# Expert stage in 256-row tiles loaded by a transposing DMA, and routed rows placed by VectorE

## What was changed

In the expert stage a tile has 256 rows, and every expert gets at least two. A transposing DMA brings a tile's rows as columns, so that TensorE does not transpose and nothing is copied out of PSUM; VectorE copies the columns to the matmuls' operand. The matmuls' PSUM has a bank for each of the four parts of the hidden layer. On TensorE the second layer of a tile stands among the first layer's matmuls of the next tile. The second factor's bias and scale are folded into one VectorE operation, silu works on two parts at once, and both parts of its split are VectorE's. The words are loaded by a DMA of their own. The scatters have one semaphore for each of the two buffers.

In the attention part TensorE sums ranks with the offsets of earlier tiles of the batch in them, VectorE works out the slots, and GpSimd only notes the words and scatters. The second scatter of a batch rewrites the gate words. The last three batches are scattered one step earlier, and the steps end one sooner.

```diff
-FT = 512
+FT = 256
+MIN_TILES = 2
+FILL = MIN_TILES * FT
...
-FIRST_STEP, LAST_STEP = -1, B + 2
+FIRST_STEP, LAST_STEP = -1, B + 1
+PROMPT = B - 3
...
+            def scatter(b, j):
+                if j == 0:
+                    pool.wait_ge(s_placed, b + 1)
+                if j:
+                    words = rows[b % 3][:, :, 2 * D:ROW]
+                    pool.wait_ge(s_scat[b % 3], 128 * (b // 3) + 64)
+                    nc.gpsimd.tensor_copy(words[:, :, M_GATE:M_GATE + 2].bitcast(F32)[:, :, 0],
+                                          words[:, :, M_SECOND:M_SECOND + 2].bitcast(F32)[:, :, 0])
                     pool.drain()
...
-                if exists(i - 3):
+                if exists(i - 3) and i - 3 < PROMPT:
                     scatter(i - 3, 1)
+                if exists(i - 2) and i - 2 >= PROMPT:
+                    for j in range(TOPK):
+                        scatter(i - 2, j)
...
+            def place(b):
+                bank, _, full = job("R", b, 0)
+                runs = keep["runs"]
+                dve.wait_ge(s_full[bank], full)
+                dve.drain()
+                nc.vector.tensor_tensor(pos[:], p_sh[:, bank, 0:NT * NE].rearrange("p (t e) -> p t e", t=NT),
+                                        runs[:, None, :].to_broadcast([P, NT, NE]), ALU.add)
+                dve.drain()
+                nc.vector.tensor_tensor(runs[:], p_sh[:, bank, NT * NE:NT * NE + NE], runs[:], ALU.add).then_inc(s_free[bank], 1)
+                for j in range(TOPK):
+                    nc.vector.tensor_tensor(picked[:, j], one[j][:], pos[:], ALU.mult)
+                dve.drain()
+                wait(dve, s_scat[b % 3], 128 * (b // 3))
+                nc.vector.tensor_reduce(out=slot[:], in_=picked[:], axis=AX.X, op=ALU.add)
+                dve.drain()
+                nc.vector.tensor_copy(slots[b % 3][:], slot[:]).then_inc(s_placed, 1)
...
-        p_h = pb("p_h", [P, 2, 2, FT])
-        p_y = pb("p_y", [P, 2, 2, D])
-        p_t = pb("p_t", [P, 2, NC, FT], F16)
+        p_h = pb("p_h", [P, KC, 2, FT])
+        p_y = pb("p_y", [P, NB, D])
...
+            def load(at, g):
+                after(sp, s_tc, g)
+                sp.dma_start(opener[:], io["routed"][bass.ds(at, 1), 0:2]).then_inc(s_rows, 16)
+                sp.dma_start_transpose(columns[:].rearrange("p a c f -> p (a c) f"), io["routed"][bass.ds(at, FT), 0:2 * D]).then_inc(s_rows, 16)
...
             def body(e, p, before):            # tensor
+                hidden(e, p, 0)
+                hidden(e, p, 1)
+                if p is not None:
+                    result(before, p, 0)
+                hidden(e, p, 2)
+                hidden(e, p, 3)
+                if p is not None:
+                    for m in range(1, KC):
+                        result(before, p, m)
...
             def body(e, p, at):                # scalar
+                first_factor(e, g, 0)
+                first_factor(e, g, 1)
+                if p is not None:
+                    load_words(at, p)
+                silu(g, 0)
+                first_factor(e, g, 2)
+                first_factor(e, g, 3)
+                silu(g, 1)
+                if p is not None:
+                    weighted(p)
...
+            def copy_columns(g):
+                dve.wait_ge(s_rows, 32 * g + 32)
+                after(dve, s_h, KC * g)
+                nc.vector.tensor_copy(xt[:], columns[:].bitcast(F16)).then_inc(s_tc, 1)
...
             def body(e, p, before):            # vector
+                product(e, g, 0)
+                product(e, g, 1)
+                product(e, g, 2)
+                copy_columns(g + 1)
+                product(e, g, 3)
+                split(e, g, p, 0)
+                if p is not None:
+                    take_result(before, p)
+                split(e, g, p, 1)
...
                 for b in range(NB):            # gpsimd
+                    pool.wait_ge(s_yw, NB * g + b + 1)
+                    nc.gpsimd.tensor_tensor(tick[:, b:b + 1], tick[:, NB:NB + 1], tick[:, NB:NB + 1], ALU.add).then_inc(s_tick, 1)
                     nc.gpsimd.indirect_dma_start(out=io["out"].rearrange("b s d -> (b s) d"), out_offset=bass.IndirectOffsetOnAxis(
+                        ap=tokens[:, b, :].bitcast(I32), axis=0), in_=yw[:, b, :], in_offset=None,
+                        bounds_check=TOKENS - 1, oob_is_err=False, compute_op=ALU.add).then_inc(s_sc[b], 16)
```

More of the change, by code:

```diff
@@ L31 @@
 NE, HID, TOPK = 8, 512, 2
-FT = 512
+FT = 256
 NB = FT // P
+MIN_TILES = 2
+FILL = MIN_TILES * FT
+FILL_ROWS = 512
+FILLS = FILL // FILL_ROWS
 KC = HID // P
 TOKENS = B * S
-REGION = TOKENS + FT
-META = 8
-M_TOKEN, M_GATES, M_FIRST = 0, 2, 6
+REGION = TOKENS + FILL
+META = 6
+M_TOKEN, M_GATE, M_SECOND = 0, 2, 4
+USED = 4
 ROW = 2 * D + META
@@ L76, in wait, with after @@
     eng.wait_ge(sem, value)
-def wait_on_tick(nc, pool, tick, column, sem, value):
+def after(eng, sem, value):
     if isinstance(value, int) and value <= 0:
         return
-    pool.wait_ge(sem, value)
-    nc.gpsimd.tensor_tensor(tick[:, column:column + 1], tick[:, NB:NB + 1], tick[:, NB:NB + 1], ALU.add)
+    eng.wait_ge(sem, value)
 LEAD_BATCHES = 2
-FIRST_STEP, LAST_STEP = -1, B + 2
+FIRST_STEP, LAST_STEP = -1, B + 1
+PROMPT = B - 3
 JOB_SLOTS = {0: ("V", 1, 0), 1: ("V", 1, 1), 2: ("T", 3, 0), 3: ("T", 3, 1), 4: ("D", -1, 0), 5: ("D", -1, 1), 6: ("QK", 3, 0),
@@ L156, in stored_expert @@
     return (i - 1) // 2 if i % 2 and 0 <= (i - 1) // 2 < NE else None
-T_COUNT, T_FIRST, T_FILL = range(3)
+T_COUNT, T_FIRST, T_FILL, T_LAST = range(4)
 def fill(nc, sp, io, kept, e, s_fill):
     at = sp.value_load(kept["table"][0:1, T_FILL, e:e + 1], min_val=e * REGION, max_val=e * REGION + TOKENS)
-    sp.dma_start(io["routed"][bass.ds(at, FT), :].rearrange("(p b) r -> p b r", p=P), kept["fill_rows"][:]).then_inc(s_fill, 16)
+    for part in range(FILLS):
+        sp.dma_start(io["routed"][bass.ds(at + part * FILL_ROWS, FILL_ROWS), :].rearrange("(p b) r -> p b r", p=P), kept["fill_rows"][:]).then_inc(s_fill, 16)
 def build_setup(nc, io, keep):
@@ L507, in build_attention @@
         one = [sb(f"one{j}", [P, NT, NE]) for j in range(TOPK)]
-        pick, pick2, pos = sb("pick", [P, NT, NE]), sb("pick2", [P, NT, NE]), sb("pos", [P, NT, NE])
+        pick, pos = sb("pick", [P, NT, NE]), sb("pos", [P, NT, NE])
+        picked, slot = sb("picked", [P, TOPK, NT, NE]), sb("slot", [P, TOPK, NT])
         chosen = sb("chosen", [P, NT, NE], BF16)
         slots = [sb(f"slots{p}", [P, TOPK, NT], I32) for p in range(3)]
-        slot = sb("slot", [P, NT])
-        ranks, first = sb("ranks", [P, 2, NT, NE]), [sb(f"first{j}", [P, NT]) for j in range(TOPK)]
+        first = [sb(f"first{j}", [P, NT]) for j in range(TOPK)]
         qs, ks, v, mx = keep["qs"], keep["ks"], keep["v"], keep["mx"]
@@ L687, in place @@
                 pool.drain()
[L688 to L694, removed]
@@ L695, in place @@
                 nc.gpsimd.tensor_scalar(keep["token"][:], keep["token"][:], float(S), 0.0, ALU.add, ALU.add)
                 pool.drain()
-                for j in range(TOPK):
-                    nc.gpsimd.tensor_tensor(pick2[:], one[j][:], pos[:], ALU.mult)
-                    pool.drain()
[L700 to L705, removed]
@@ L756, in _ @@
                 if exists(i - 2):
-                    place(i - 2)
+                    note(i - 2)
                 if exists(i):
@@ L1087, in expert_tables @@
                     dve.drain()
+                nc.vector.tensor_scalar(table[:, T_LAST, :], first_f[:, 1:NE + 1], -1.0, None, ALU.add)
                 nc.vector.tensor_copy(table[:, T_FIRST, :], first_f[:, 0:NE]).then_inc(s_tab, 1)
@@ L1156, in _ @@
                             logits(i - 1)
+                    if exists(i - 2) and n == 8:
+                        place(i - 2)
                     if split_expert(i) is not None:
@@ L1293, in rank @@
                 flat = chosen[:].rearrange("p t e -> p (t e)")
-                nc.tensor.matmul(p_sh[:, bank, 0:NT * NE], keep["before_bf"][:], flat, start=True, stop=True)
-                nc.tensor.matmul(p_sh[:, bank, NT * NE:2 * NT * NE], keep["ones_bf"][:], flat, start=True, stop=True).then_inc(s_full[bank], 1)
+                for t in range(NT):
+                    nc.tensor.matmul(p_sh[:, bank, NT * NE:NT * NE + NE], keep["ones_bf"][:], chosen[:, t, :], start=(t == 0), stop=(t == NT - 1))
+                for shift in range(1, NT):
+                    nc.tensor.matmul(p_sh[:, bank, NE * shift:NE * NT], keep["ones_bf"][:], flat[:, 0:NE * (NT - shift)], start=(shift == 1), stop=False,
+                                     skip_group_check=True)
+                nc.tensor.matmul(p_sh[:, bank, 0:NT * NE], keep["before_bf"][:], flat, start=False, stop=True,
+                                 skip_group_check=True).then_inc(s_full[bank], 1)
             for b in range(LEAD_BATCHES):
@@ L1384, in build_experts @@
```

(206 more changed lines are left out.)

118 lines of the change are left out of this document (35 added, 83 removed).

## What the kernel has to compute

```python
x = x + attention(layernorm(x))          # band of half width w // 2
X = layernorm(x)
gating = softmax(X @ Wg + bg)            # 8 experts
top_k_indices = argsort(gating)[..., -2:]
h1 = einsum('bsd,edh->bseh', X, W1) + b1  # 256 -> 512
h3 = einsum('bsd,edh->bseh', X, W3) + b3
h = silu(h1 * h3)
expert_outputs = einsum('bseh,eho->bseo', h, W2) + b2  # 512 -> 256
mixed = sum(topk_w * take(expert_outputs, top_k_indices))
out = x + mixed @ Wf + bf
```

## The kernel as it stood

| | |
|---|---|
| time, median of 3 runs (lowest to highest) | 1587.94 us (1583.54 to 1592.65) |
| profiled execution, its time / span of the profile | 1594.56 / 1592.8 us |
| busy, of the span: TensorE / VectorE / ScalarE / GpSimd | 1353.8 / 1004.4 / 915.3 / 744.1 us |
| 60 to 640 us (attention): TensorE / VectorE / GpSimd busy, clock | 468.1 / 367.6 / 267.2 of 580 us, 0.87 |
| 930 to 960 us: TensorE busy, clock | 0.0 of 30 us, 0.50 |
| first transposes of the expert stage begin on TensorE | 960.66 us |
| 1180 to 1560 us (experts): TensorE / VectorE / ScalarE / GpSimd busy, clock | 379.6 / 265.8 / 249.5 / 177.9 of 380 us, 1.00 |
| 16 transposes of one tile at 1313 us: TensorE busy | 1.06 us |
| second-layer matmuls at 1311 us: start to start | 0.11 us |

### Profiler output for the unedited kernel

The page is one execution under the profiler, slowest core; times in us unless marked ns, Lnnn a source line. Parts: engine busy times, 40 slices in busy tenths (PEclk is TensorE's granted clock), DMA queues, the critical chain, the costliest instruction groups (busy, mean ns, idle before and its releaser), DMA issues. The chain is left out here.

```text
span 1592.8 us, 44444 instructions
## 1 busy us (share of the span) xinstructions
PE 1353.8 (85%) x17368; PEld 831.5 (52%) x17368; DVE 1004.4 (63%) x2063; ACT 915.3 (57%) x1403; POOL 744.1 (47%) x977
## 2 busy tenths in 40 slices
PE   6667888888888788888888608999999999999997
PEld 5534454545545455445554404656656566565664
DVE  4225667776667767677565424667667677776765
ACT  1344766656665556755545205776666666666665
POOL 2021324646475455754546561344453544535445
PEclk9867999989989889898885658999999999999999
DMA  6455453645536446453632223354343543534233
GB/s 124 156 147 137 116 149 102 178 120 155 153 105 181 117 129 179 119 161 96 180 89 82 94 81 107 53 125 107 69 97 56 125 100 66 116 49 73 49 68 46
DMA packets 148766, 177.40 MB, mean 111 GB/s; under 512 B 37488, under 2 KB 120944, under 8 KB 148608
## 3 DMA queue, kind: packets, MB, share of 16 engines
q1 hardware_dynamic: 107968, 118.77, 27.4%
q0 software_dynamic: 27456, 33.85, 12.6%
q10 hardware_dynamic: 13184, 22.56, 4.7%
HBM read 86.41 MB, written 91.05 MB: 111 GB/s over the span
## 5 line engine op out<-in xcount | busy, mean ns | idle before, releaser
L988 DVE TENSOR_REDUCE mx<-p_max 128x4 f32<-128x736 f32 (+1 forms) x256 | 219.3, 856 | 206.9 <-PE p_max L1228 206.2
L814 ACT ACTIVATE probs<-p_exp,unscale 128x736 f32<-128x736 f32 (+1 forms) x256 | 210.2, 821 | 200.0 <-PE p_exp L1228 197.6
L1599 POOL DMA_INDIRECT out<-yw,meta x148 | 239.7, 1620 | 37.4 <-issue 37.4
L85 POOL TENSOR_TENSOR tick<-tick 128x1 f32<-128x1 f32 x148 | 100.7, 680 | 319.2 <-ACT yw L1532 319.2
L1517 ACT ACTIVATE t<-p_h,b,undo 128x512 f32<-128x512 f32 x148 | 114.9, 776 | 99.8 <-PE p_h L1468 97.3
L1573 DVE TENSOR_SCALAR t<-p_h,undo,b 128x512 f32<-128x512 f32 x148 | 119.5, 808 | 81.3 <-PE p_h L1468 81.3
L1221 PE MATMUL p_max<-mask,ident_bf 64*64 64x368 bf16 (+1 forms) x1024 | 93.6, 355 | 88.8 <-DVE mx L988 87.9
L1566 DVE SCALAR_TENSOR_TENSOR h_lo<-hf,h_scale,h_hi 128x512 f16<-128x512 f32 x148 | 111.2, 751 | 70.8 <-ACT h_hi L1526 70.8
L1468 PE MATMUL p_h<-xt_hi,w_hi 128*128 128x512 f16 x496 | 147.6, 379 | 1.0 <-issue 0.5
L1468 PE MATMUL p_h<-xt_hi,w_lo 128*128 128x512 f16 x496 | 147.6, 379 | 0.0
L1468 PE MATMUL p_h<-xt_lo,w_hi 128*128 128x512 f16 x496 | 147.6, 379 | 0.0
(11 more groups left out here) (251 smaller groups left out, 2975.4 us busy)
## 6 DMA issues: line engine op xcount, KB each, us to landing
tile_rows<-routed SPq DMA_DIRECT2D x38, 520.0 KB, 3.7
qk_dram<-qk_hi SPq DMA_DIRECT2D x128, 128.0 KB
qs<-qk_dram SPq DMA_DIRECT2D x64, 192.0 KB, 4.8
ks<-qk_dram SPq DMA_DIRECT2D x64, 192.0 KB, 5.6
x_in<-in_x SPq DMA_DIRECT2D x16, 512.0 KB, 4.3
qk_dram<-qk_lo SPq DMA_DIRECT2D x64, 128.0 KB
w_mat<-in_W ACTq DMA_DIRECT2D x16, 512.0 KB, 5.3
out<-x_sb SPq DMA_DIRECT2D x16, 512.0 KB
```

What stands on the lines that cost most here:

```text
L814: nc.scalar.activation(probs[r % 3][:, :, 0:hi - lo].rearrange("p (e s) w -> p e s w", e=2), p_exp[:, :, 0:2 * WIN].rearrange("p e (s w) - ...
L988: nc.vector.tensor_reduce(out=maxes, in_=p_max[:, :, 0:2 * WIN].rearrange("p e (s w) -> p e s w", s=2)[:, :, :, 0:hi - lo], axis=AX.X, op= ...
L1599: nc.gpsimd.indirect_dma_start(out=io["out"].rearrange("b s d -> (b s) d"), out_offset=bass.IndirectOffsetOnAxis(ap=meta[:, b, M_TOKEN:M_T ...
```

## Measured

New time over old: 0.9513, so faster.

| | before | after |
|---|---|---|
| median, lowest to highest of 10 runs | 1590.3 us, 1583.54 to 1610.03 | 1513.28 us, 1507.27 to 1520.03 |
| ratio, 95% interval | | 0.9513, 0.948 to 0.9547 |
| profiled execution, time / span | 1594.56 / 1592.8 us | 1515.64 / 1513.9 us |
| first TensorE work of the expert stage | 960.66 us | 958.21 us |
| from there to the end of the span | 632.1 us | 555.7 us |

A forecast was written before the change was run, and what follows sets the result against it. The prediction took TensorE to bound the kernel once routing is done. Its terms, expert stage 48 us and transition 13 us saved, 4 us given back, summed as 1588 - 48 - 13 + 4 = 1531; it predicted 1530 us, range 1487 to 1610.

The forecast's parts named there:

- TensorE bounds the stage, and its work falls from 614 to 538 us: Expert stage: TensorE is the limit; 16.6 us a large tile, 7.8 a small one; TensorE alone would save 75 us.
- 69 tiles: Expert stage: estimated number of 256-row tiles, at least 64 needed, in place of 37 tiles of 512 rows.
- 8.2 us a tile: Expert stage: time taken for a small tile, over TensorE's 7.8 us; 69 x 8.2 + 18 = 584 us.
- The feared wait for a scatter: Expert stage, scatter loop: two scatters cost 4.6 us, plus landing, before their buffer is free.
- the stage's saving: Expert stage: 584 us after the change, saving 48.
- The transposing load must land within some 7 us: Expert stage, one column buffer: at 10 us or more each tile waits, 708 us, so 1655; slower by over 0.5%: 0.19.
- 13 us saved in the transition: Before the expert stage: last batches placed by VectorE, not GpSimd, and scattered a step earlier; about 13 us saved.
- 4 us given back by the placement on VectorE: Attention rounds: the placement's small VectorE operations give back about 4 us.
- the stage's fixed part: Expert stage: the 18 us added to the tiles' time in 69 x 8.2 + 18 = 584.

## Looking back

### Why the prediction was nearly right, and what was mis-sized

The main cause of the gain is that TensorE, which bounds the expert stage before and after, executes less. Tiles of 256 rows hold 17,408 rows where tiles of 512 held 18,944, and a DMA transposes what TensorE transposed before. 37 tiles of 16.49 us became 68 of 7.86 us: 76 of the 77 us, of which 49 are the three large tiles fewer and 26 the shorter work on the same rows. With the tile counts rounded back to 74 small tiles the kernel took 1557.8 us instead of 1513.3; with the transposes put back on TensorE 1552.7 us; with both 1605.6 us, which is over the 1587.6 us of the kernel before in the same series.

Point by point:

- *TensorE bounds the stage, and its work falls from 614 to 538 us.* Right: 610 to 534, measured as tiles times duration. (614 less 538 is 76, where the prediction has 75, and its price of 0.11 to 0.12 us for a second-layer matmul gives 16.7 to 17.2 us for a large tile, not 16.6; the tile measured 16.49.) I estimated 69 tiles, there were 68, worth 8 us.
- *8.2 us a tile, because ScalarE, VectorE and the scatter loop have half the time.* This is the step that failed in size. The tile took 7.86 us, TensorE's sum of 7.8 and nothing beside it: 0.34 x 68 = 23 us. In a tile GpSimd still idled 3.66 us. The feared wait for a scatter that must land before its buffer is free did occur, but in 480 us only once for long: ScalarE waited 5.4 us for it and TensorE then stood idle for 2.7 us. Spread over all tiles that is 0.04 us a tile and not 0.4. With one tile more forecast than there was, the stage's saving was forecast as 48 us and was 76.
- *The transposing load must land within some 7 us; at 10 us the kernel would take 1655.* It did not happen. The copy that needs the columns was released by TensorE in the steady state; ahead of the first tile, with nothing else to wait for, the load was issued at 953.80 us and the copy started at 957.72, under 4 us later. TensorE waited for the copied columns once between 1000 and 1480 us, 2.7 us, and that was the late scatter of the point before. The prediction's 1655 us also lay outside its own range, which ended at 1610.
- *13 us saved in the transition, because the last batches are placed by VectorE and scattered a step earlier.* Right: from the last work of the attention part to the first of the expert stage the traces have 14 us less.
- *4 us given back by the placement on VectorE.* Probably too little: the attention work ended 7 us later on average in four traces with the new routing than in two with the old, though the four alone spread over 7 us. VectorE's six instructions of placement took 1.1 us in one batch (702.18 to 703.30 us in the trace of after), so up to 18 us for 16 batches if none of it were hidden; which part of the 7 us is theirs, and which comes from the prompt scatters and their waits, was not separated. With the whole routing undone the kernel took 1517.9 us: a net gain of 5 to 7 us where 9 were forecast, too small for the runs to tell from none.
- *The new order of work.* The prediction gave it no gain of its own, and nothing measured speaks for one: with as many rows as before and the transposes on TensorE the new kernel's ratio to the old one was 1.0118 (1.0029 to 1.0206). It may be what keeps TensorE fed at 256 rows; whether the old order could have done so was not tried.

The forecast change was 48 + 13 - 4 = 57 us off, the measured one is 77. Of the 20 us between them the stage has 28 too few (31 from the tile's time and number, less 3 because the stage's fixed part was 21 us and not 18); the routing half went the other way by 6.5, since in the two profiles its stage starts only 2.5 us sooner where 9 were forecast; and the two profiled spans lie 2 us further apart than the medians. With the median of before at 1590.3 us instead of 1587.94 after more runs, the forecast of 1530 us stands 17 above the measured 1513.3, inside the range.

### What to carry to other kernels

Where one engine is busy 99% or more of a stage, count what it executes, filling included: 8 experts with partly filled last tiles cost 2,560 extra rows at a tile of 512 and 1,024 at 256, and a filling row costs as much as a real one. A smaller tile keeps that gain only if the other engines fit the shorter tile; add up each one's instructions for a tile. Here all stayed under TensorE, and TensorE's sum without a surcharge gave the tile's time, 7.86 us and, with the transposes put back on TensorE, 8.31. What it missed were stalls at single places, near the loads of the next expert's weights: 3 us in 480 in one kernel and 9 to 10 in two others. Where an engine waits for its neighbour, follow the wait back to its start: TensorE's wait for the columns began with a scatter. Work started earlier on one queue at a transition may push back what stands behind it (likely here, but not separated), so measure both sides of the transition.

### What the runs showed of the hardware

- The transposing load of 256 x 512 two-byte elements (256 KB) took 3.9, 3.3 and 3.3 us from issue to first use at the stage's start in three kernels (953.80 to 957.72 us in after). Plain loads took 2.7 and 5.1 us for the same 256 KB in the two kernels with the transposes on TensorE, and 3.8 us for 520 KB in the kernel before. In the steady state the transposing load's issue alone took 1.23 us of the queue's time, where the one-row load ahead of it took 0.22 us. The Trainium skill, "Advanced Engine Details and Errata", section "X-Bar Transpose (TRN2)", says that transposing DMAs are as fast as plain ones. These times agree as far as the whole time of a load goes, since those of the transposing loads lie between those of the plain ones; a rate can't be read from them, because latency is in them.
- The profile's count of DMA packets under 512 bytes rose from 37,488 to 126,650. With plain loads in place of the transposing ones, and all else as after, it was 54,753, so some 72,000 of the 89,000 more are the transposing loads'. The share of the DMA engines in the stage rose from 0.41 (1180 to 1560 us of before) to 0.56 (1000 to 1480 us of after) at 77 and 91 GB/s. TensorE was busy for 477.2 of the 480 us all the same.
- The accumulating scatters of 128 rows took 3.8 us from issue to landing in the median of the stage (1000 to 1480 us of after), 2.7 at the least and 10.2 at the most.
- VectorE copied 128 x 1024 fp16 elements out of SBUF in 0.43 us and out of PSUM, in the run with the transposes on TensorE, in 0.69 us.
- Matmuls of 256 columns started 0.109 us apart (7.86 us for the 72 of a tile) with a weight load of 0.098 us before each: the weight loads stayed hidden at half the columns, and a first-layer matmul cost half of its 0.216 us before.
